# Longer rings of gathered rows, paired node rows and masks stored by lanes in a graph network kernel

**Profile.** One profiled execution on the slowest core, in us unless ns is written; L12 is line 12 of the kernel. 1 busy time (PEld: TensorE's weight loads), 2 busy tenths in 40 slices (PEclk: granted clock), 3 DMA queues, 4 the chain that ended last, 5 costly groups with the idle time before them and its releaser, 6 DMA issues. The chain is left out here.

```text
span 6325.7 us, 76772 instructions
## 1 busy us (share of the span) xinstructions
PE 3954.5 (63%) x19865; PEld 2967.8 (47%) x19865; DVE 3240.8 (51%) x9212; ACT 2400.3 (38%) x7596; POOL 3482.8 (55%) x3620
## 2 busy tenths in 40 slices
PE   5267776766777777774555555555555555555999
PEld 3145555555555555553343334443433333334666
DVE  5444444444444444453555555555655555556345
ACT  3222222222222222232455545454545454544221
POOL 3366666666666666655555555555555555552222
PEclk8578888888888888886666666666666666666999
DMA  3544444445444444443343334344433333434231
GB/s 107 180 137 140 141 139 140 139 139 144 140 139 142 138 142 141 140 115 90 106 120 106 114 115 116 112 115 116 117 112 114 110 112 110 114 110 130 77 95 41
DMA packets 338812, 767.24 MB, mean 121 GB/s; under 512 B 79990, under 2 KB 178392, under 8 KB 338238
## 3 DMA queue, kind: packets, MB, share of 16 engines
q0 software_dynamic: 202704, 594.02, 33.6%
q1 hardware_dynamic: 135662, 168.07, 8.1%
HBM read 712.95 MB, written 58.60 MB: 122 GB/s over the span
## 5 line engine op out<-in xcount | busy, mean ns | idle before, releaser
L1430 POOL DMA_INDIRECT gat_steps_rows<-table,edges x1712 | 1660.0, 970 | 1228.9 <-PE gat_steps_sum_ps L1862 557.3
L826 POOL DMA_INDIRECT flow_rows<-table,edges x1708 | 1624.2, 951 | 1051.9 <-issue 424.2
L1862 PE MATMUL gat_steps_sum_ps<-gat_steps_rows,gat_steps_onehot 128*128 128x264 f32 x3424 | 1135.7, 487 | 270.4 <-issue 219.8
L1173 PE MATMUL flow_sum_ps<-flow_rows,flow_onehot 128*128 128x256 bf16 x5124 | 843.0, 311 | 507.9 <-issue 298.7
L1862 PEld LDWEIGHTS gat_steps_sum_ps<-gat_steps_rows,gat_steps_onehot 128*128 128x128 f32 x3424 | 772.7, 237 | 484.9 <-issue 286.3
L899 DVE TENSOR_TENSOR acc<-flow_sum_ps,acc 128x256 f32 x854 | 360.3, 422 | 1123.8 <-PE flow_sum_ps L1173 572.4
L1173 PEld LDWEIGHTS flow_sum_ps<-flow_rows,flow_onehot 128*128 128x128 bf16 x5124 | 549.5, 112 | 722.0 <-issue 384.2
L1729 ACT ACTIVATE gat_steps_rows<-gat_steps_rows 128x64 f32<-128x64 f32 x3424 | 829.9, 335 | 7.1 <-issue 7.1
L1583 DVE TENSOR_TENSOR acc<-gat_steps_sum_ps,acc 128x264 f32 x856 | 370.1, 432 | 892.9 <-remote 544.1
L1808 PE MATMUL gat_steps_lanes_ps<-ident,gat_steps_score 128*64 128x128 f32 x214 | 73.6, 447 | 968.6 <-ACT gat_steps_score L1706 835.0
L1225 PE MATMUL flow_y_ps<-flow_w,flow_hid 128*128 128x256 f32 x1568 | 510.9, 458 | 169.2 <-issue 89.1
(11 more groups left out here) (381 smaller groups left out, 5679.3 us busy)
## 6 DMA issues: line engine op xcount, KB each, us to landing
gat_steps_drow<-drow SPq DMA_DIRECT2D x107, 512.0 KB
gat_steps_rows<-table,edges POOLq DMA_INDIRECT x1712
flow_rows<-table,edges POOLq DMA_INDIRECT x1708
expert_w<-in_L_ffn_w SPq DMA_DIRECT2D x16, 1024.0 KB
table<-start_parts SPq DMA_DIRECT2D x49, 192.0 KB, 1.8
gat_steps_mask<-masks SPq DMA_DIRECT2D x428, 12.1 KB
table<-flow_row SPq DMA_DIRECT2D x49, 130.0 KB
gat_steps_self_row<-table SPq DMA_DIRECT2D x49, 130.0 KB
```

Source lines behind the costliest of these rows:

```text
L826: nc.gpsimd.indirect_dma_start(out=rows[n % RING][:, t, :], out_offset=None, in_=g["table0"][:, :], in_offset=bass.IndirectOffsetOnAxis(ap ...
L1173: ins = t.matmul(sum_ps[i % 2][:, :], onehot[i // AHEAD % 2][:, i % AHEAD * T + u, :], rows[i % RING][:, u, part * D:(part + 1) * D], star ...
L1430: nc.gpsimd.indirect_dma_start(out=rows[w % RING][:, t, 0:RW], out_offset=None, in_=g["table1"][:, :], in_offset=bass.IndirectOffsetOnAxis ...
L1862: ins = t.matmul(sum_ps[(w * SPW + s) % BANKS][:, :], onehot[k][:, i, :], rows[r][:, i, :], start=(i == s * T), stop=(i == s * T + T - 1))
```

**Old kernel.**

| what | value |
|---|---|
| time, median of 3 | 6302.45 us (6287.04 to 6319.56) |
| the profiled execution | 6327.53 us, span 6325.7 us |
| busy over the span | PE 3954.5, DVE 3240.8, ACT 2400.3, POOL 3482.8 us |
| start stage, 0 to 227 us | DMA engines busy 0.37, 118 GB/s |
| flow stage, 227 to 2890 us | PE 1846.88, DVE 1247.28, ACT 727.58, POOL 1635.09 us busy; DMA 0.48, 139 GB/s; PE clock 0.83 |
| attention stage, 2890 to 5800 us | PE 1546.07, DVE 1608.70, ACT 1458.05, POOL 1660.05 us busy; DMA 0.39, 111 GB/s; PE clock 0.67 |
| experts, 5800 to 6325 us | PE 473.75 us busy; PE clock 0.96 |
| gathers, one each | L826 951 ns x1708, L1430 970 ns x1712 |
| ScalarE's wait before the fade, L1735 | 803.0 us in 97 waits whose releaser the profile doesn't name |
| first sums of the flow stage | TensorE waited 67.87 us for rows |

**Reference program.**

```python
x = x + gcn(layernorm(x))         # sums of dinv[src]*dinv[dst]*h[src] by destination, norm, relu
x = x + moe(layernorm(x))         # 8 experts, 256 wide, the two best mixed
x = x + gat(layernorm(x))         # 4 heads: softmax over a node's edges of leaky_relu(al_src+al_dst),
                                  # sum of h[src]*alpha, + x @ W_res + b_res, norm
x = x + experts(layernorm(x))     # 8 experts, 256 -> 1024 -> 256, one each, with a capacity
```

**Modification.** The ring of the flow stage has 14 steps in place of 10, that of the attention stage 4 windows in place of 3. The x and the residual of a block lie side by side in one buffer and in one array `mid`, so they are stored and fetched by one transfer each; so do the new x and its normed copy, which no longer goes to `acc`. The start stage writes four copies of the masks, ordered by window, head, tile, and a window's masks are one transfer in place of four.

```diff
@@ -278,6 +278,7 @@
         edges_kept = sem("edges_kept")
         masks_ready = sem("masks_ready")
         masks_out = sem("masks_out")
+        lanes_out = sem("lanes_out")
         span_in = sem("span_in")
         flags_ready = sem("flags_ready")
         w_turned = sem("w_turned")
@@ -350,6 +351,9 @@
                     sp.dma_start(span[:, n, 0:W], row).then_inc(span_in, 16)
                     tail = g["ends"][n, W:W + NW * W].rearrange("(w t) -> w t", t=W)
                     sp.dma_start(span[:, n, W:W + 2], tail[:, 0:2]).then_inc(span_in, 16)
+                for h in range(H):
+                    sp.dma_start(g["lane_masks"][:, h, :, :].rearrange("w t c -> w (t c)"),
+                                 g["masks"][0:NW * W, :].rearrange("(w t) c -> w (t c)", t=W)).then_inc(lanes_out, 16)
             sp.wait_ge(flags_ready, 1)
             sp.dma_start(g["flags"][:, :], head_flags[:, :, :, :].rearrange("w n h t -> w (n h t)")).then_inc(masks_out, 16)
             for m in range(SETS):
@@ -360,6 +364,7 @@
             for k in range(DEEP):
                 sp.wait_ge(rows_out[k], 16 * len(range(k, NB, DEEP)))
             sp.wait_ge(masks_out, 16 * 7)
+            sp.wait_ge(lanes_out, 16 * H)
 
         @block.vector
         def _(dve):
@@ -694,7 +699,7 @@
     with ExitStack() as ctx:
         sb, ps, sem = memory(nc, ctx, "flow")
 
-        RING = 10
+        RING = 14
         AHEAD = 7
         LAP = 70
         STARTS = (0, 18, 35, 53)
@@ -720,7 +725,9 @@
         gamma = sb("gamma", [P, D])
         beta = sb("beta", [P, D])
         node = sb("node", [P, D])
-        x_blk = [sb(f"x_blk{k}", [P, D]) for k in range(PER)]
+        pair = [sb(f"pair{k}", [P, 2 * D]) for k in range(PER)]
+        x_blk = [both[:, 0:D] for both in pair]
+        res = [both[:, D:2 * D] for both in pair]
         stats = sb("stats", [P, 3, 6])
         mv = sb("mv", [P, 3, 2])
         root = sb("root", [P, 3])
@@ -752,7 +759,6 @@
         xn2 = sb("xn2", [P, D])
         xn2_t = sb("xn2_t", [P, KC, P])
         row = [sb(f"row{k}", [P, RW]) for k in range(2)]
-        res = [sb(f"res{k}", [P, D]) for k in range(2)]
         left = sb("left", [P, NB, H])
 
         iota_ps = ps("iota_ps", P)
@@ -864,8 +870,7 @@
                 sp.wait_ge(rows_ready, b + 1)
                 sp.dma_start(g["table1"][bass.ds(at, P), :], row[k % 2][:, :]).then_inc(rows_out[k % 2], 16)
                 sp.wait_ge(res_ready, b + 1)
-                sp.dma_start(g["x_mid"][bass.ds(at, P), :], x_blk[k][:, :]).then_inc(x_out[k % 2], 16)
-                sp.dma_start(g["residual"][bass.ds(at, P), :], res[k % 2][:, :]).then_inc(rows_out[k % 2], 16)
+                sp.dma_start(g["mid"][bass.ds(at, P), :], pair[k][:, :]).then_inc(x_out[k % 2], 16)
 
             def lap(j):
                 for c, _, _, n in quarters(j):
@@ -878,7 +883,7 @@
             for k in range(2):
                 count = (NB + 1 - k) // 2
                 sp.wait_ge(x_out[k], 16 * count)
-                sp.wait_ge(rows_out[k], 32 * count)
+                sp.wait_ge(rows_out[k], 16 * count)
 
         @block.vector
         def _(dve):
@@ -999,11 +1004,9 @@
             def residual(n, k):
                 dve.wait_ge(products_ready, n + 1)
                 dve.wait_ge(xn2_ready, n + 1)
-                if has(n, 2):
-                    dve.wait_ge(rows_out[k % 2], (n - k % 2) * 16)
                 xb = x_blk[k][:, :]
                 ch.link(v.tensor_tensor(xb, xb, next_beta[:, :], ALU.add))
-                v.tensor_tensor(res[k % 2][:, :], y_ps[1][:, 0:D], res_bias[:, :], ALU.add).then_inc(res_ready, 1)
+                v.tensor_tensor(res[k][:, :], y_ps[1][:, 0:D], res_bias[:, :], ALU.add).then_inc(res_ready, 1)
 
             def piece(s, n, c):
 
@@ -1115,7 +1118,7 @@
             def table_row(n, k):
                 act.wait_ge(products_ready, n + 1)
                 if has(n, 2):
-                    act.wait_ge(rows_out[k % 2], (n - k % 2) * 16)
+                    act.wait_ge(rows_out[k % 2], (n - k % 2) * 8)
                 heads = y_ps[0][:, 0:RW].rearrange("p (h n) -> p h n", n=HW_)
                 st = tile_at(g["state"], n, 2 * H)
                 s.copy(st[:, 0:H], y_ps[0][:, RW:NA])
@@ -1284,7 +1287,7 @@
 
     with ExitStack() as ctx:
         sb, ps, sem = memory(nc, ctx, "gat_steps")
-        RING = 3
+        RING = 4
         BANKS = 3
         TICKS = 3
         STAGES = 9
@@ -1327,12 +1330,13 @@
         share = sb("share", [P, 2, H])
         den = sb("den", [P, H])
         self_row = sb("self_row", [P, RW])
-        res = sb("res", [P, D])
-        x_mid = sb("x_mid", [P, D])
+        mid = sb("mid", [P, 2 * D])
+        x_mid, res = mid[:, 0:D], mid[:, D:2 * D]
         others = sb("others", [P, D])
         mine = sb("mine", [P, D])
         node = sb("node", [P, D])
-        x_new = sb("x_new", [P, D])
+        after = sb("after", [P, 2 * D])
+        x_new, x_normed = after[:, 0:D], after[:, D:2 * D]
         stats = sb("stats", [P, 2, 6])
         mv = sb("mv", [P, 2, 2])
         root = sb("root", [P, 2])
@@ -1435,8 +1439,7 @@
         def _(sp):
             def load(w, k):
                 at_least(sp, max_ready, w - 1)
-                for h in range(H):
-                    sp.dma_start(mask[k][h * W:(h + 1) * W, :], g["masks"][bass.ds(w * W, W), :]).then_inc(flags_in[k], 16)
+                sp.dma_start(mask[k][:, :], g["lane_masks"].rearrange("w h t c -> (w h t) c")[bass.ds(w * WH, WH), :]).then_inc(flags_in[k], 16)
                 sp.dma_start(flags[k][:, :, :, :].rearrange("one n h t -> one (n h t)"), g["flags"][bass.ds(w, 1), :]
                              ).then_inc(flags_in[k], 16)
                 at_least(sp, onehot_t_ready, w - 1)
@@ -1446,14 +1449,13 @@
             def fetch(k):
                 at = row_of(nc, sp, g, k)
                 at_least(sp, var_ready[1], k)
-                for into, arr in ((self_row, "table1"), (res, "residual"), (x_mid, "x_mid")):
+                for into, arr in ((self_row, "table1"), (mid, "mid")):
                     sp.dma_start(into[:, :], g[arr][bass.ds(at, P), :]).then_inc(fetched, 16)
 
             def store(k):
                 at = row_of(nc, sp, g, k)
                 sp.wait_ge(normed[1], k + 1)
-                sp.dma_start(g["ends_x"][bass.ds(at, P), 0:D], x_new[:, :]).then_inc(stored, 16)
-                sp.dma_start(g["ends_x"][bass.ds(at, P), D:2 * D], tile_at(g["acc"], k, RA)[:, 0:D]).then_inc(stored, 16)
+                sp.dma_start(g["ends_x"][bass.ds(at, P), :], after[:, :]).then_inc(stored, 16)
 
             with nc.allow_non_contiguous_dma(reason="the gate's 8 columns"):
                 for t, src in ((gamma[:, :], a["L1_gnn_gamma"].partition_broadcast(P)),
@@ -1475,7 +1477,7 @@
                     store(k)
                     if k + 1 < NB:
                         fetch(k + 1)
-            sp.wait_ge(stored, 32 * NB)
+            sp.wait_ge(stored, 16 * NB)
 
         @block.vector
         def _(dve):
@@ -1484,7 +1486,7 @@
 
             def spread_dst(w, k, trip):
 
-                dve.wait_ge(flags_in[k], trip * (16 * (H + 2)))
+                dve.wait_ge(flags_in[k], trip * (16 * 3))
                 at_least(dve, dst_ready, w)
                 v.tensor_scalar(onehot_t[:, :], drow[k][:, :], g["pidx"][:, 0:1], None, ALU.is_equal).then_inc(onehot_t_ready, 1)
 
@@ -1620,7 +1622,7 @@
 
             def join(k):
                 dve.wait_ge(normed[0], k + 1)
-                at_least(dve, stored, 32 * k)
+                at_least(dve, stored, 16 * k)
                 ch.link(v.tensor_tensor(node[:, :], node[:, :], gamma[:, :], ALU.mult))
                 ch.link(v.tensor_tensor(x_new[:, :], node[:, :], x_mid[:, :], ALU.add))
                 norm_stats(1, x_new[:, :])
@@ -1736,7 +1738,7 @@
 
             def share_out(k):
                 act.wait_ge(share_scaled, k + 1)
-                act.wait_ge(fetched, 48 * (k + 1))
+                act.wait_ge(fetched, 32 * (k + 1))
                 acc = headed_one(tile_at(g["acc"], k, RA)[:, 0:RW])
                 for h in range(H):
                     c = slice(h * C, (h + 1) * C)
@@ -1750,7 +1752,7 @@
 
             def norm(n, k):
                 act.wait_ge(scale_ready[n], k + 1)
-                src, out = ((node[:, :], node[:, :]), (x_new[:, :], tile_at(g["acc"], k, RA)[:, 0:D]))[n]
+                src, out = ((node[:, :], node[:, :]), (x_new[:, :], x_normed[:, :]))[n]
                 s.activation(out, src, ACT.Identity, bias=offset[:, n:n + 1], scale=rstd[:, n:n + 1]).then_inc(normed[n], 1)
 
             def tick(at):
@@ -1867,7 +1869,7 @@
                 pe.wait_ge(normed[1], k + 1)
                 at_least(pe, logits_kept, k)
                 for c in range(KC):
-                    ins = t.transpose(xt_ps[:, c, :], tile_at(g["acc"], k, RA)[:, c * P:(c + 1) * P], g["ident"][:, :])
+                    ins = t.transpose(xt_ps[:, c, :], x_normed[:, c * P:(c + 1) * P], g["ident"][:, :])
```

(4 more changed lines are left out.)

**Forecast.** The prediction took full rings waiting for TensorE's sums to bound the flow and attention stages, and VectorE to pace the start stage's stores. It summed 6302 + 12 - 8, about 6306 us, with a range of 6235 to 6362.

**Outcome.** Run time went up by 3.6%.

The changed kernel takes 6527.79 us (median of 8 runs, 6511.05 to 6544.5) against 6303.48 us (8 runs, 6287.04 to 6319.56): a ratio of 1.0355, with a 95% interval of 1.0334 to 1.0376. It is slower by 224 us. The profiled executions have spans of 6511.6 us and 6325.7 us, 186 us apart: of the changed kernel a rather quick execution was profiled (6513.4 us), of the kernel before a slow one (6327.53 us, above all eight that were timed). So lengths from one pair of traces are good to some tens of us.

A forecast was written before the change was run, and what follows sets the result against it.

The forecast's parts named there:

- the rate of the copies: Start stage: four mask copies, 5.3 MB, were priced at 184 GB/s, 29 us, or at 96 GB/s, 55 us.
- the likely case: Start stage: 5.3 MB of mask copies at 184 GB/s take 29 us, about half fitting beside the table stores.
- the worst: Start stage: 5.3 MB of mask copies at 96 GB/s, 55 us, all added to the time.
- +10 to +15 us: Start stage: time added by the four mask copies, issued ahead of the 49 table stores.
- Nothing fitted beside the stores: Start stage: about half of the copies' 29 us should fit beside the table stores, whose pace VectorE sets.
- its strongest rival: Start stage: copies precede table stores in the queues, parts buffers fill, 6345 us; slower by over 0.5% had chance 0.25.
- The full rings: Flow and attention stages: POOL waits for TensorE, so longer rings bring 0 to -10 us in each.
- The shorter queue of SP: SP queue: about 4 issues a window spared, but it waits for VectorE and ScalarE; nothing ending a stage is shortened.

**Why the prediction was wrong.**

The main cause of the slowdown is four copies of the masks from HBM to HBM in the start stage, each with 107 rows. 107 is prime, and all four copies ran on one of the sixteen DMA engines: the engines' mean busy share was 0.06, one sixteenth, at 27 GB/s. 4 x 107 x 12.35 KB = 5.3 MB at 27 GB/s is 196 us, and the start stage ended 195.4 us later (422.5 in place of 227.1 us), out of 224 us between the medians. With 112 rows, 5% more bytes, the share reached 0.96 at 323 GB/s while the same copies ran, the start stage ended at 243.1 us and the kernel was within 0.6% of the one before (ratio 1.0055); without the copies the ratio was 0.9977. The forecast was 6306 us, no change, with an upper end of 6362 us; it was wrong.

- **The step that failed: the rate of the copies.** The prediction took 5.3 MB and divided it by rates read in windows of the start stage of before, 184 GB/s (29 us) for the likely case and 96 GB/s (55 us) for the worst. Those were rates of other transfers: at 184 GB/s the table stores of 128 rows each, at a share of 0.49, so on at least eight engines. The copies ran at 27 GB/s. The term "+10 to +15 us" was 195 us. With 112 rows it measured 16 us, near the term, but by two errors that cancel: the copies ran faster than 184 GB/s (5.5 MB in 19 us) and hardly overlapped with the stores. The volume was right; that a share of 0.32 to 0.49 leaves room for more says nothing when the added transfer can use one engine only.
- **The Trainium skill** (DMA: Bandwidth & Descriptors, Why a DMA increments its semaphore by 16 and not by 1) states that a plain transfer runs on the largest number of engines, up to 16, that divides the slowest dimension of both its sides. By that rule, the traces agree in four sizes: 107 and 109 rows had a DMA share of 0.06, 111 rows 0.19 (three sixteenths), and 112 rows up to 0.96.
- **Nothing fitted beside the stores.** The prediction let half of the copies run beside the table stores, whose pace VectorE set. It had also named the right mechanism for its strongest rival: the copies stand ahead of the stores in the same queues, and the six buffers of parts fill. That happened. ScalarE, which fills the buffers, stood still 199.11 us until the first store had landed, and the issuing queue was itself held (117.19 us for the four copies, 47.71 us for the flags behind them). The rival was priced at 6345 us, with the same wrong rate (its own terms, 6302 + 55 - 8, give 6349). With one engine and no overlap it would have given 6302 + 196 = 6498 us. At 112 rows, where all four copies had landed some 19 us after the first was issued, 16 us of delay remained, so there too little fitted beside the stores.
- **The full rings: right.** The step was that POOL waits for TensorE's sums and hardly anyone for rows, so that 14 and 4 places bring nothing. The evidence was stronger than the prediction read it: it took 68 of the 142.9 us of waits for rows in the flow stage for the first fill, but that wait stands in the sum twice, once for the matmuls (67.9 us) and once for the weight loads (68.0 us), and only 7 us are left. With the rings alone the ratio was 1.0031 (1.0013 to 1.0049): no gain, and a small loss that wasn't foreseen and whose place wasn't found. That the releases without a name were the same wait as the named ones wasn't shown.
- **The shorter queue of SP: roughly right.** The forecast was that fewer, larger transfers shorten nothing that ends a stage. Rings and pairs together, without the masks part, had a ratio of 0.9977 (0.9953 to 1.0), which leaves the pairs a gain of perhaps half a per cent; it wasn't measured alone.
- **What stays open.** By ratios to the kernel before the masks part is worth 1.0355 / 0.9977, 3.8% or 239 us of 6303; the start stage holds 195 us of it. With 112 rows the masks part is worth 49.5 us, of which 16 us lie in the start stage. So some 30 to 45 us lie later. They could come from reading a window's masks in one transfer, from the copies being there, or from chance between runs. On one chip, one trace each, the attention stage took 2822 us with four mask loads a window and 2845, 2851 and 2864 us with one (112, 111 and 109 rows copied). With 112 rows copied but not read, on another chip, the ratio was 1.0033 (1.001 to 1.0055), which leaves reading them a share of 1.0055 / 1.0033, 0.2%, within the intervals, and doesn't decide it.

**What to carry to other kernels.**

Before adding a transfer, look at the number of rows in its outermost dimension, not only at its bytes: copies of 107 rows moved at 27 GB/s, of 111 at 80 GB/s, and of 112 at about 290 GB/s (5.5 MB in 19 us). Where the natural count is prime, pad it or take rows that are already there. A transfer that the next stage doesn't wait for can still hold everything issued after it on the same queue: price it by the rate that its own row count gives it, and try it behind what the next stage waits for (that order wasn't tried here). And a ring whose producer keeps waiting for its consumer is full (in the flow stage 182 named waits in 854 steps, and 152 without a name); making it longer gained nothing here.

**What the runs showed of the hardware.**

- The number of rows set how many of the sixteen DMA engines a copy from HBM to HBM used: share 0.06 with 107 and 109 rows, 0.19 with 111, up to 0.96 with 112. With two copies of 107 rows issued the share was still 0.06, so they shared one engine.
- One DMA engine alone copied from HBM to HBM at 27 GB/s with rows of 12.35 KB, three at 80 GB/s (26.7 GB/s each). With practically all sixteen busy (0.96) it was 323 GB/s, or 21 GB/s for each busy engine, so the gain was less than in proportion there.
- Transfers on one engine can hold the queue that issues them: after a copy of 107 rows (1.32 MB) issued in 0.88 us, the second took 17.07 us and the fourth 51.41 us, about what one engine needs for a copy (1.32 MB at 27 GB/s is 49 us). A store of 107 rows and 107 KB behind them took 47.71 us to be issued in place of 0.22 us.
- The same kernel took 6303.48, 6262.81 and 6314.78 us in three sessions, 0.8% apart, with each session's own medians good to some tenths of a per cent. A change of half a per cent can be read only beside the kernel before on the same chip.
